# Query and key products of two token blocks placed inside the waits of the block in front, ahead of the token loop

**Trace summary.** One profiled execution on the slowest core, in us unless ns is written; L12 is line 12 of the kernel. 1 busy time (PEld: TensorE's weight loads), 2 busy tenths in 40 slices (PEclk: granted clock), 3 DMA queues, 4 the chain that ended last, 5 costly groups with the idle time before them and its releaser, 6 DMA issues.

```text
span 751.8 us, 18491 instructions
## 1 busy us (share of the span) xinstructions
PE 712.7 (95%) x7353; PEld 579.6 (77%) x7368; DVE 406.6 (54%) x1086; ACT 330.9 (44%) x701; POOL 201.9 (27%) x160
## 2 busy tenths in 40 slices
PE   4999999999999999999999999999889999999965
PEld 1788888888888888888888898777757766776632
DVE  4743323332764534435433233367478888888775
ACT  3426456454444444453443454554224544453432
POOL 2510001001977547456430000001022123212110
PEclk9999999999999999999999999999989999999998
DMA  7241333332231231231121211814001101101100
GB/s 248 95 172 48 129 120 105 126 119 87 68 123 47 87 119 31 87 119 31 31 63 31 63 31 32 282 69 170 1 1 29 41 1 42 42 12 30 43 16 28
DMA packets 46629, 56.78 MB, mean 76 GB/s; under 512 B 15088, under 2 KB 35824, under 8 KB 45328
## 3 DMA queue, kind: packets, MB, share of 16 engines
q1 hardware_dynamic: 41840, 39.20, 17.0%
q0 software_dynamic: 3328, 16.78, 6.2%
q10 hardware_dynamic: 1440, 0.53, 0.3%
HBM read 51.19 MB, written 2.16 MB: 71 GB/s over the span
## 4 chain that ended last, share of the span: by engine, by line
PE 82%; DVE 10%; issue 3%; DMA 2%; ACT 1%; SPq 0%; DVEq 0%; ACTq 0%
PE bank L228 66%; PE bank L425 4%; PE bank L582 3%; PE bank L439 3%; PE bank L416 3%; DVE s_sb L1284 3%; DMA stage<-in_w_xq 2%; DVE y_sb L1261 1%; PE bank L545 1%; DMA stage<-in_w_xo 1%; DVE X L1344 1%; DVE y_quant L1251 1%; DVE h_max L1291 1%; PE bank L554 0%; PE bank L604 0%
## 5 line engine op out<-in xcount | busy, mean ns | idle before, releaser
L228 PE MATMUL bank<-ctx_high,wk_high 128*128 128x258 f32 x512 | 147.5, 288 | 0.2
L228 PE MATMUL bank<-ctx_low,wk_high 128*128 128x258 f32 x512 | 144.6, 282 | 0.0
L228 PE MATMUL bank<-ctx_high,wk_low 128*128 128x258 f32 x512 | 144.2, 282 | 0.0
L228 PEld LDWEIGHTS bank<-ctx_high,wk_high 128*128 128x128 f32 x512 | 96.8, 189 | 13.7 <-issue 13.3
L228 PE MATMUL bank<-wv_high,ctx_high 128*128 128x512 f32 x256 | 105.9, 414 | 0.0
L728 ACT ACTIVATE vals<-bank 128x512 f32<-128x512 f32 x64 | 38.3, 599 | 144.1 <-PE bank L228 144.1
L228 PE MATMUL bank<-wv_low,ctx_high 128*128 128x512 f32 x256 | 101.2, 395 | 0.0
L228 PE MATMUL bank<-wv_high,ctx_low 128*128 128x512 f32 x256 | 100.8, 394 | 0.0
L228 PEld LDWEIGHTS bank<-ctx_low,wk_high 128*128 128x128 f32 x512 | 96.7, 189 | 0.0
L228 PEld LDWEIGHTS bank<-ctx_high,wk_low 128*128 128x128 f32 x512 | 96.4, 188 | 0.0
L718 ACT ACTIVATE kT<-bank,bxk 128x257 f32<-128x257 f32 x128 | 60.3, 473 | 56.6 <-PE bank L228 56.4
(11 more groups left out here) (204 smaller groups left out, 1371.2 us busy)
## 6 DMA issues: line engine op xcount, KB each, us to landing
raw<-in_ctx_t SPq DMA_DIRECT2D x32, 514.0 KB, 4.0
stage<-in_w POOLq DMA_DIRECT2D x16, 1024.0 KB, 5.9
X<-in_x SPq DMA_DIRECT2D x4, 512.0 KB, 4.0
v_last<-last_values SPq DMA_DIRECT2D x32, 64.0 KB
out<-X SPq DMA_DIRECT2D x8, 256.0 KB, 2.4
stage<-in_w_xv SPq DMA_DIRECT2D x1, 1024.0 KB, 9.2
stage<-in_w_xq SPq DMA_DIRECT2D x1, 1024.0 KB, 12.6
stage<-in_w_xk SPq DMA_DIRECT2D x1, 1024.0 KB, 5.6
```

Of the source, the lines that this page charges most:

```text
L228: last = pe.matmul(to, left(i, c), right(j, c), start=(c == 0 and i + j == 0), stop=(c == C - 1 and i == 1))
```

**Old kernel.**

| what | us |
|---|---|
| median of three runs | 750.49 (750.22 to 752.71) |
| profiled execution | 753.57 |
| its span in the trace | 751.8 |
| TensorE busy in the span | 712.7 |
| VectorE busy | 406.6 |
| ScalarE busy | 330.9 |

**Task.**

```
def _L0_attn_ref(x, Wq, Wk, Wv, Wg, bg, Wo, bo, ln_gamma, ln_beta):
    Q = split_heads(x @ Wq); K = split_heads(x @ Wk); V = split_heads(x @ Wv)
    G = jax.nn.swish(x @ Wg + bg)
    Dmask = gammas[:, None, None] ** jnp.maximum(diff, 0.0) * causal
    scores = jnp.einsum('bhtd,bhsd->bhts', Q, K) / scale
    ret = jnp.einsum('bhts,bhsd->bhtd', scores * Dmask[None], V)
    ...
    ln = (ret - mu) / jnp.sqrt(var + LN_EPS) * ln_gamma + ln_beta
    return ln * G @ Wo + bo
def _L0_ffn_ref(x, W1, b1, W2, b2):
    h = bitlinear(x, W1, b1)
    h = jax.nn.gelu(h, approximate=False)
    return bitlinear(h, W2, b2)
x = x + _L0_xattn_ref(_layernorm(x), ctx_1024, ...)
x = x + _L0_attn_ref(_layernorm(x), ...)
x = x + _L0_ffn_ref(_layernorm(x), ...)
```

**Change tried.** In the filling, three calls replace `tail(0)`, `tail(1)` and the loop's first turn: `first_tail()`, `second_tail()` and `tail(2)`; the loop begins at 3. `tail` no longer has the switches `back` and `down`. The products of queries and keys of block 1 stand in `first_tail`, those of block 2 in `second_tail`, and `tail(2)` leaves them out. The tokens of blocks 1 and 2 are turned in bank 7 and not in bank 2. The turned queries and keys of block 1 have memory of their own, `tqT_second` and `tkT_second`, because its scores now stand ahead of the output product of block 0, whose input `gT` is written where `tqT` and `tkT` lie. The first `feed_up` is no longer cut in two halves by `turn_retained`. ScalarE and VectorE get the same three functions with their own instructions in a matching order; GpSimd and SP are as before.

```diff
+        tqT_second, tkT_second = sb("tqT_second", [C, P], F32, R + 48 * K), sb("tkT_second", [C, P], F32, R + 50 * K)
...
+        def tokens_bank(t):
+
+            return 7 if isinstance(t, int) and t in (1, 2) else 2
...
             def turn_tokens(t):
                 pe.wait_ge(t_scaled, t + 1)
-                if later(t):
+                if tokens_bank(t) == 2 and later(t):
                     pe.wait_ge(gates_biased, t)
...
+            def first_tail():
+
+                for n in range(3):
+                    project_tokens(0, n, False)
+                turn_queries_keys(0)
+                project_tokens(0, 3, False)
+                turn_tokens(1)
+                retention_scores(0)
+                project_tokens(1, 0, False)
+                retain(0)
+                project_tokens(1, 1, False)
+                turn_retained(0)
+
+            def second_tail():
+
+                project_tokens(1, 2, False)
+                turn_queries_keys(1)
+                turn_gated(0)
+                retention_scores(1)
+                project_gated(0, 4, False)
+                project_tokens(1, 3, False)
+                turn_tokens(2)
+                retain(1)
+                project_tokens(2, 0, False)
+                turn_retained(1)
+                project_tokens(2, 1, False)
+                pe.wait_ge(qkv_kept, 7)
+                turn_quantised(0)
+                feed_up(0, range(4))
+
+            def tail(t, more=True):
+                if later(t - 2):
+                    project_tokens(t, 0)
+                    project_tokens(t, 1)
+                turn_gated(t - 1)
+                project_tokens(t, 2)
+                project_gated(t - 1, 4)
...
-            tail(0, back=False, down=False)
-            tail(1, down=False)
-            with pe.Fori(2, T - 1) as t:
+            first_tail()
+            second_tail()
+            tail(2)
+            with pe.Fori(3, T - 1) as t:
                 tail(t)
```

More of the change, by code:

```diff
@@ L531, in retention_scores @@
                         rows = slice(DH * j, DH * (j + 1))
-                        last = pe.matmul(bank[S_BANK[j]][:, g * P:(g + 1) * P], tkT[rows, g, :], tqT[rows, g, :],
+                        last = pe.matmul(bank[S_BANK[j]][:, g * P:(g + 1) * P], keys[rows, g, :], queries[rows, g, :],
                                          start=True, stop=True)
@@ L619, in tail @@
+            def tail(t, more=True):
[5 more added lines that the diff above has]
+                project_gated(t - 1, 4)
                 turn_queries_keys(t)
[L620 to L623, removed]
+                project_tokens(t, 3)
+                retention_scores(t)
+                feed_down(t - 2, range(FC) if more else range(FC // 2))
@@ L624, in tail @@
                 if more:
                     turn_tokens(t + 1)
-                if back:
-                    turn_quantised(t - 1)
+                turn_quantised(t - 1)
                 retain(t)
                 if more:
[L630 to L634, removed]
+                    feed_up(t - 1, (0, 1))
+                    turn_retained(t, t - 1)
+                    feed_up(t - 1, (2, 3))
@@ L838, in keep_quantised, with gate_tanh @@
                 act.activation(yqT[:, :, :], bank_b[0][:, 0:D].rearrange("p (c n) -> p c n", c=C), ACT.Copy).then_inc(yT_kept, 1)
[L840 to L850, removed]
+            def gate_tanh(t):
+                act.wait_ge(gates_biased, t + 1)
+                act.activation(th_sb[:, :], z_sb[:, :], ACT.Tanh, scale=0.5).then_inc(tanh_ready, 1)
@@ new lines, in keep_retained, with first_tail @@
+            def keep_retained(t):
+                act.wait_ge(retained, t + 1)
+                act.activation(rT_sb[:, :, :], bank[4][:, :].rearrange("p (g n) -> p g n", g=C), ACT.Copy).then_inc(rT_kept, 1)
+            def first_tail():
+                for n in range(3):
+                    keep_projected(0, n)
+                keep_queries_keys(0)
+                tokens_high(1)
+                gate_tanh(0)
+                keep_projected(1, 0)
+                keep_retained(0)
+                keep_projected(1, 1)
@@ new lines, in second_tail, with tail @@
+            def second_tail():
+                keep_projected(1, 2)
+                keep_queries_keys(1)
+                gated_high(0)
+                tokens_high(2)
+                gate_tanh(1)
+                keep_retained(1)
+                keep_projected(2, 0)
+                keep_projected(2, 1)
+                keep_quantised(0)
+            def tail(t, more=True):
+                for n in range(4):
+                    activate_hidden(t - 2, n)
+                if later(t - 2):
+                    keep_projected(t, 0)
+                    keep_projected(t, 1)
+                gated_high(t - 1)
+                round_hidden(t - 2, 0)
+                round_hidden(t - 2, 1)
@@ L1345, in add_retained, with first_tail @@
                 hold(dve, 7, r_added, t + 1)
[L1347 to L1362, removed]
+            def first_tail():
+                measure_tokens(1)
+                scale_tokens(1)
+                gate(0)
+                tokens_low(1)
+                decay_scores(0)
+                finish_gate(0)
@@ new lines, in second_tail, with tail @@
+            def second_tail():
+                scale_retained(0)
+                gate_retained(0)
+                gated_low(0)
+                decay_scores(1)
+                measure_tokens(2)
+                scale_tokens(2)
+                add_retained(0, 4)
+                measure_normed(0)
+                gate(1)
+                tokens_low(2)
+                quantise_tokens(0)
+                finish_gate(1)
+            def tail(t, more=True):
+                scale_retained(t - 1)
+                bias_hidden(t - 2, 0)
+                gate_retained(t - 1)
+                for n in range(1, 4):
+                    bias_hidden(t - 2, n)
+                measure_part(t - 2, 0, 2)
+                measure_part(t - 2, 1, 2)
+                scale_hidden(t - 2, 2, 2 * (t - 2) + 2, h_quant)
+                gated_low(t - 1)
@@ L1375, in tail @@
                 gate(t)
                 decay_scores(t)
-                if down and more:
+                if more:
                     add_forward(t - 2)
```

60 lines of the change are left out of this document (26 added, 34 removed).

**Forecast.** TensorE (82% of the span) was taken as the bound, losing 6.06 us to waits and 3.54 to clock; the new order brings block 1's output product from 570.31 to 564.95, 5.35 us less, so 750.49 becomes 745.1; range 743.6 to 747.8.

**Outcome.** Faster: a run takes 0.69% less time than it did.

The changed kernel takes 747.34 us (median of five runs, 745.8 to 748.18) beside 751.18 (750.22 to 752.71) for the kernel before in the same comparison. The ratio of paired runs is 0.9931, 95% interval 0.9914 to 0.9949: 0.69% faster, 5.2 us of 751, and between 3.8 and 6.5. The two medians themselves differ by 3.8. The profiled execution is 746.60 with a span of 744.6; that of before was 753.57 and 751.8.

What follows compares the result with a forecast made beforehand.

Steps and rivals of the forecast that it cites:

- the level of the median: Whole kernel: 5.35 us subtracted from the median of before, 750.49, to give 745.1, bounds 743.6 to 746.1.
- the walk: New order timed with durations of before, from `turn_tokens(1)` at 526.1 to block 1's output product at 564.95.
- The clock: TensorE behind the long waits of the filling: 0.40 + 1.25 and 0.86 + 1.03, 3.54 us, expected back at full clock.
- The waits: TensorE's waits from block 0's gate product to block 1's output product: from 6.06 to about 5.
- The cover of the table load: ScalarE's 1.28 table load behind `yqT`: ends before the first GELU can start, 0.5 of cover left, costed at nothing.
- The gating: Block 0 on VectorE, from the start of its statistics to the end of the gated block: 3.32.
- The loop behind: After block 1's output product: order as before on all engines, same phase, blocks of 25.76.
- a new fall: Rival: clock falls in a new place, likeliest around the third block's waits of 0.95 and 1.55; 746.7; chance 0.12.
- one missing fall: Rival: timed runs of before lacked the second clock fall (1.89), so the gain is 3.46, 747.0; chance 0.13.
- Nothing gained: Rival: the chain without TensorE decides block 1's output product, the gain turns into waiting ahead of it; 750.5; chance 0.04.
- slower: Rival: TensorE stays at 1.2 GHz through many short waits, up to 2.8 more per product; 753.5 with three; chance 0.02.
- The smaller form: Ahead of `feed_down(0)`: hidden block comes 4.6 sooner, its reader 5.35; 0.7 lost if the transfer has nothing to spare.

Runs made afterwards that it cites:

- the filled waits: Kernel before, nothing moved, matmuls whose result nobody reads put into TensorE's waits of the filling: ratio 0.9955, stretch 43.42 for 47.04.
- the second pull alone: Changed kernel with block 1's query and key products put back behind `turn_retained(0)`, only block 2's pulled: ratio 1.001 against the kernel before, stretch 46.26.
- VectorE's order undone: Changed kernel with `tT_low` of block 1 again behind the four decay multiplications on VectorE: ratio 0.9997 against the kernel before, stretch 46.75.

**Why the prediction was right.**

The prediction was 5.35 us less; the stretch lost 5.23 and the paired runs 5.2. The steps came as walked, so the sum was not luck; the level of the median is another matter (below). Point by point, with times from the start of `turn_tokens(1)`, 526.1 in the walk and 524.67 in the trace after:

| step | walk | after |
|---|---|---|
| query product of block 1 | 2.0 | 2.01 |
| `retain(0)` | 4.8 | 4.96 |
| `turn_retained(0)` | 8.85 | 8.83 |
| `scores(1)` | 13.9 | 13.89 |
| `turn_tokens(2)` | 20.7 | 20.63 |
| query product of block 2 | 22.7 | 22.64 |
| `feed_up(0)` | 30.0 | 30.05 |
| output product of block 1 | 38.85 | 38.96 |

(The prediction's list of signs says 38.7 for the last row; its own walk gives 38.85.)

- **The clock.** Expected at 1.00 through the stretch, found so. Its size was taken as 3.54 from four pairs of rows; the filled waits gave 3.62: 1.58 behind the first fall and 2.09 behind the second, where 1.65 and 1.89 were priced. That is the step on which most of the sum stood, and it was tried by itself.
- **The waits.** Total about 5 was expected; as far as the trace puts a releaser to them they are 0.31, 0.32, 0.40, 0.94, 0.52 and 1.31, 3.8 in all. Most of the difference is a way of counting: the walk begins a wait when the next matmul could have been issued, the profile when the last one has run out. The 1.31 before the output product is 1.50 by the walk's count (559.31 + 2.82 to 563.63), where 1.55 was put; by that count the waits of after add up to some 4.9. So the prediction's "from 6.06 to about 5" sets two counts side by side; in the profile's brackets it is 6.06 to 3.8.
- **The cover of the table load** was put at 0.5 and is 0.61. The quantisation of block 0's rows, which the prediction leaves out, took 3.90 for 4.11 and was off the path.
- **The gating** of block 0 took 3.33 (534.20 to 537.53) for 3.32.
- **The loop behind** keeps its phase: 25.89 from one output product to the next (563.63 to 589.52), before 25.80 (570.31 to 596.11).
- **The level was off.** 747.34 lies above the forecast's own bounds, 743.6 to 746.1, in the part of the range that was kept for a new fall and for one missing fall. The trace shows no new fall, and the clock of the runs speaks against a missing one (next point), so that the range held the number is in part luck. I subtracted from 750.49, the median of three runs shown; in the comparison it is 751.18, which is 0.7 of the 2.2 by which 745.1 came out too low. The other 1.5 is that the medians of five runs each differ by 3.8, where the stretch and the paired ratio give 5.2; the ratio's interval just holds both, and what parts them stays open. Beside the experiments the kernel before has medians of 752.18 and 752.88, with single runs from 749.95 to 754.96.
- **Rivals.** No new fall of the clock. That the timed runs of before had not lost what the profile lost would have made the timed gain 1.8 to 3.5, which lies just outside 3.8 to 6.5. The mean granted clock of every run speaks against it too: its median is 0.993 in the five runs of the changed kernel and 0.986 in the 40 runs of before beside the experiments (0.982 to 0.991). The difference of 0.007 is what the stretch alone lost in the trace, 0.11 of 48 us in a span of 751.8. Runs of before at 0.991 may lack one of the falls. Nothing gained, and slower, did not come: only 1.31 of waiting stands before the output product. A kernel that gains nothing can be made with one undone edit, the second pull alone or VectorE's order undone (1.001 and 0.9997), but by other means than these rivals name: a long wait of TensorE comes back.
- **The smaller form** of that rival, a late transfer ahead of `feed_down(0)`, did not come: no wait stands in front of it in the trace after (571.29).

**What to carry to other kernels.**

In these traces a long wait of the matmul engine was paid twice, once as a wait and once in the clock behind it: the clock fell behind waits of 1.97 to 3.76 and not behind those of 1.55 and 1.31. Price both, and look for the second in the rows that follow the wait. Work pulled into such a wait can be worth more than the wait: block 1's two products were worth 4.45 of the stretch (46.26 to 41.81), for waits of 2.70 and 0.72. Filling a wait with throw-away matmuls showed within one run how much of it is the clock. Pulling work on one engine needs the others' order to follow: here one subtraction on VectorE decided whether the change gave 0.69% or nothing, and once the last gap was closed, VectorE made TensorE wait one block later.

**What was not expected of the hardware.**

The size of the clock's share at the end of the kernel: two waits of 3.12 and 3.70 there lower the mean granted clock of the 26 us from 715 to 741 to 0.80, and filling them took some 3 us off and narrowed the spread of the runs from 2.4 us (five) to 1.2 (six). The clock does not fall at the same place in every execution: when the first wait ended, it had fallen in the trace of after, where the 16 transposes behind it took 1.89, and not yet in that of the second pull alone, where they took 1.22 (granted clock 0.50 and 1.00). First after, then that kernel:

```profile
718.84 1.89 PE L601 MATMUL bank<-idb,hq 128*128 128x128 bf16 x16 [3.12 <-DVE hq L1369]
```

```profile
723.62 1.22 PE L601 MATMUL bank<-idb,hq 128*128 128x128 bf16 x16 [3.12 <-DVE hq L1369]
```

The Trainium skill, "TensorE: Matmul & The Clock Gate", section "What's actually happening", says that the window of activity runs free of the kernel. These two rows, and that runs of the same kernel differ less once no fall is left, agree with it; no run here shows the window itself.

VectorE's slow step in the quantisation moved. In the kernel before, the scaling took 1.53 (L1261) and the subtraction ahead of it 0.48 (L1249); in the one after, the scaling takes 0.48 and the subtraction 1.31, with the same two additions on GpSimd. VectorE before, then VectorE and GpSimd after:

```profile
547.42 0.48 DVE L1249 TENSOR_SCALAR y_sb<-X,y_moments 128x512 f32<-128x512 f32 x1
...
549.53 1.53 DVE L1261 TENSOR_SCALAR y_sb<-y_sb,y_quant 128x512 f32<-128x512 f32 x1
```

```profile
547.17 1.31 DVE L1311 TENSOR_SCALAR y_sb<-X,y_moments 128x512 f32<-128x512 f32 x1
...
550.12 0.48 DVE L1323 TENSOR_SCALAR y_sb<-y_sb,y_quant 128x512 f32<-128x512 f32 x1
```

```profile
546.92 1.28 POOL L1054 TENSOR_TENSOR X<-X,row_bo 128x512 f32 x1
548.68 1.29 POOL L1060 TENSOR_TENSOR X<-X,row_b 128x512 f32 x1 [0.48 <-DVE y_sb L1311]
```

The slow instruction started within GpSimd's addition and ended 0.28 after it (548.20 to 548.48). The Trainium skill, "SBUF — State Buffer", section "Who interferes with whom", says that a VectorE instruction in one of the modes that use two ports, which operations such as this one can enter, and a GpSimd instruction exclude each other for their whole length, and that the order of issue decides who is blocked; these rows agree, with 1.31 for 0.48 and an end 0.28 behind the addition's. That the instruction ran in such a mode, no run here shows.
